# Attention with routed experts: placing of tokens moved to GpSimd, row writing moved to ScalarE

**Profile.** The page is one execution under the profiler, slowest core; times in us unless marked ns, Lnnn a source line. Parts: engine busy times, 40 slices in busy tenths (PEclk is TensorE's granted clock), DMA queues, the critical chain, the costliest instruction groups (busy, mean ns, idle before and its releaser), DMA issues.

```text
span 1073.2 us, 20456 instructions
## 1 busy us (share of the span) xinstructions
PE 1020.2 (95%) x6383; PEld 468.1 (44%) x6383; DVE 896.3 (84%) x2465; ACT 714.9 (67%) x1531; POOL 377.1 (35%) x781
## 2 busy tenths in 40 slices
PE   8899999999999999999999999999999999999970
PEld 4222223333333333333333333333323999999970
DVE  4899888999999998999999999999964877776656
ACT  5057777777777777777777777777778555555534
POOL 8523332222222333222222333232323555543334
PEclk9579999999999999999999999999999999999995
DMA  6612361142225221111111221221014444454426
GB/s 192 174 30 64 81 158 40 39 118 39 40 39 141 61 48 42 42 39 40 40 39 40 57 54 44 42 40 39 6 34 131 163 148 162 156 171 165 162 92 230
DMA packets 56933, 92.37 MB, mean 86 GB/s; under 512 B 12422, under 2 KB 33542, under 8 KB 54518
## 3 DMA queue, kind: packets, MB, share of 16 engines
q1 hardware_dynamic: 50524, 80.68, 27.2%
q0 software_dynamic: 4720, 9.99, 2.9%
q10 hardware_dynamic: 1584, 0.41, 0.2%
HBM read 48.68 MB, written 18.37 MB: 62 GB/s over the span
## 4 chain that ended last, share of the span: by engine, by line
PE 73%; DVE 11%; SPq 6%; POOL 3%; issue 3%; DMA 2%; ACT 1%; ACTq 0%; DVEq 0%; POOLq 0%
PE acc L427 21%; PE score_ps L418 20%; PE block_ps L405 19%; DVE block_max L757 6%; PE score_ps L565 4%; SPq L376 2%; POOL onehot L1162 2%; SPq L378 2%; PE acc L575 1%; PE misc L435 1%; PE block_ps L575 1%; PE block_ps L565 1%; SPq L375 1%; SPq L377 1%; DMA q_mem<-wb 1%
## 5 line engine op out<-in xcount | busy, mean ns | idle before, releaser
L757 DVE TENSOR_REDUCE block_max<-block_ps 128x1 f32<-128x512 f32 x1024 | 660.6, 679 | 64.1 <-PE block_ps L405 56.7
L677 ACT ACTIVATE probs<-score_ps 128x512 f32<-128x512 f32 x1024 | 551.7, 605 | 210.5 <-PE score_ps L418 204.9
L427 PE MATMUL acc<-probs,v_grp 128*9 128x512 f32 x2048 | 268.6, 596 | 0.1
L405 PE MATMUL block_ps<-k_mem,q_mem 72*128 72x512 bf16 x512 | 204.0, 401 | 1.9 <-DVE v_last L738 1.4
L418 PE MATMUL score_ps<-q_mem,k_mem 75*128 75x512 bf16 x512 | 197.5, 386 | 0.0
L405 PE MATMUL block_ps<-spare,q_mem 72*128 72x512 bf16 x512 | 194.5, 380 | 0.0
L418 PE MATMUL score_ps<-q_mem,spare 75*128 75x512 bf16 x512 | 192.9, 382 | 1.5 <-ACT probs L677 0.7
L418 PEld LDWEIGHTS score_ps<-q_mem,spare 75*128 75x128 bf16 x512 | 49.5, 97 | 149.1 <-ACT probs L677 116.7
L418 PEld LDWEIGHTS score_ps<-q_mem,k_mem 75*128 75x128 bf16 x512 | 50.2, 98 | 138.6 <-ACT probs L677 103.7
L1301 POOL DMA_INDIRECT y_disp<-y_s,dest_s x71 | 69.5, 979 | 107.3 <-DVE y_s L1045 102.6
L565 PE MATMUL score_ps<-xT_s,k_mem 128*128 128x128 f32 x760 | 98.1, 277 | 3.1 <-issue 2.9
(11 more groups left out here) (175 smaller groups left out, 1071.2 us busy)
## 6 DMA issues: line engine op xcount, KB each, us to landing
k_mem<-wb SPq DMA_DIRECT2D x48, 324.0 KB
q_mem<-q_dram SPq DMA_DIRECT2D x32, 288.0 KB
k_mem<-k_dram SPq DMA_DIRECT2D x48, 192.0 KB
spare<-k_dram SPq DMA_DIRECT2D x48, 192.0 KB
x_s<-x_disp SPq DMA_DIRECT2D x71, 65.0 KB
spare<-y_disp SPq DMA_DIRECT2D x8, 512.0 KB, 6.9
q_mem<-wb SPq DMA_DIRECT2D x12, 324.0 KB
x_all<-wb SPq DMA_DIRECT2D x11, 324.0 KB
```

What stands on the lines that cost most here:

```text
L405: nc.tensor.matmul(block_ps[:, (u * MAX_BLOCKS + i) % RING, :], q_rows[slot][0:ROWS, q:q + P], k_rows[slot][0:ROWS, h, n * HALF:(n + 1) * ...
L427: ins = nc.tensor.matmul(acc[32 * h:32 * h + VW, :], v_grp[slot][:, kt, h, :], probs[:, kt % 2, h, :], start=(kt == 0), stop=(kt == KT - 1 ...
L677: nc.scalar.activation(probs[:, kt % 2, h, :], score_ps[:, (n * GH + h) % RING, :], ACT.Exp, scale=SCALE).then_inc(s["exp_done"], 1)
L757: nc.vector.tensor_reduce(block_max[:, odd, i % 2, i // 2:i // 2 + 1], block_ps[:, (u * MAX_BLOCKS + i) % RING, :], AX.X, ALU.max).then_in ...
```

**Timings so far.**

| what | value |
|---|---|
| time, median of 3 | 1072.87 us (1070.48 to 1073.25) |
| the profiled execution: time; span | 1074.88 us; 1073.2 us |
| granted TensorE clock, mean | 0.971 |
| busy: TensorE; VectorE; ScalarE; GpSimd | 1020.2; 896.3; 714.9; 377.1 us |
| VectorE, placing of a tile: sum and base; twice the gathered position with its read; reciprocal; product; cast | 155, 166; 2 x (176 + 77); 152; 148; 160 ns |
| VectorE, writing the normalised row | 329 ns |
| ScalarE, an exponential of 128x512; a copy of 128x128 | 605; 261 ns |

**Computes.**

```python
x = layernorm(x + attention(x))              # attention: softmax(q k^T / sqrt(8)) v, then the output projection
logits = x @ Wr + br
pr, idx = top_k(logits, 2)
w = softmax(pr)
y = sum over the two experts e of token t: w * ((silu(x @ W1[e] + b1[e]) * (x @ W2[e] + b2[e])) @ W3[e] + b3[e])
out = layernorm(x + y)
```

**Modification.** The positions, the running bases and the two gates of each tile are computed by GpSimd (`place`), which reads the ranks from a copy in SBUF that ScalarE makes (`keep_ranks`). The sum over the eight experts that one VectorE instruction made is now three halving additions, and the reciprocal is a power. The normalised row is written by ScalarE (`first_norm`) as scale times y plus shift; GpSimd works out the shift in `deviation`. TensorE waits for the copy of the ranks where it waited for the placing.

```diff
@@ -123,7 +123,7 @@
         y1 = sb("y1", [P, 4, HID])
         stats = sb("stats", [P, 4, 6])
         mv = sb("mv", [P, 4, 2])
-        rstd = sb("rstd", [P, 4, 2])
+        rstd = sb("rstd", [P, 4, 4])
         xrow = sb("xrow", [P, 4, TOPK, XW])
         x1T = sb("x1T", [P, 4, HID])
         logits = sb("logits", [P, 4, E])
...
@@ -136,6 +136,7 @@
         pos_e = sb("pos_e", [P, 4, E])
         pos_x = sb("pos_x", [P, 4, TOPK, E])
         pos_f = sb("pos_f", [P, 4, TOPK])
+        ranks = sb("ranks", [P, 4, 2 * E])
         pos_u = sb("pos_u", [P, 8, TOPK], U32)
 
         w1 = sb("w1", [P, E, DFF])
...
@@ -220,8 +221,8 @@
 
         block = ctx.enter_context(nc.Block())
         ROWS_DMAS = 1 + PARTS
-        NORM_STEPS, LN_STEPS, ROUTE_STEPS, CHOOSE_STEPS, PLACE_STEPS, MAX_STEPS = 2, 3, 4, 4, 7, 6
-        FREE = PLACE_STEPS - 1
+        NORM_STEPS, LN_STEPS, ROUTE_STEPS, CHOOSE_STEPS, PLACE_STEPS, MAX_STEPS = 2, 3, 4, 4, 9, 6
+        DEV_STEPS = 4
         ADD_STEPS = 2 + 8
         FFN_LOADS = 2 + E + 3
         LAST_STEPS = (STEPS - 1) % SLOTS + 1
...
@@ -537,7 +538,8 @@
                         max_blocks(plan[kt][4:])
                         scores(u, kt, 3, slot)
                         if kt == 2 and epi:
-                            pe.wait_ge(s["place_steps"], e * PLACE_STEPS + FREE)
+                            if e > 0:
+                                pe.wait_ge(s["ranks_out"], e)
                         if kt == 5 and has_next:
                             if epi:
                                 pe.wait_ge(s["ln_steps"], e * LN_STEPS + 1)
...
@@ -658,6 +660,17 @@
                 act.wait_ge(s["x1T_done"], e + 1)
                 nc.scalar.copy(x1T[:, rr, :], bank[:, 2 * P:3 * P]).then_inc(s["x1T_out"], 1)
 
+            def first_norm(e, rr):
+                act.wait_ge(s["pool_ln"], (e + 1) * DEV_STEPS)
+                if e >= 4:
+                    act.wait_ge(row_sent[rr], e // 4 * TOPK * 16)
+                nc.scalar.activation(xrow[:, rr, 0, 0:HID], y1[:, rr, :], ACT.Identity, scale=rstd[:, rr, 1:2],
+                                     bias=rstd[:, rr, 3:4]).then_inc(s["x1_done"], 1)
+
+            def keep_ranks(e, rr):
+                act.wait_ge(s["ranks_done"], e + 1)
+                nc.scalar.copy(ranks[:, rr, :], misc[:, 392:392 + 2 * E]).then_inc(s["ranks_out"], 1)
+
             for n in range(RING):
                 nc.scalar.activation(warm[:, n:n + 1], pows[:, 0:1], ACT.Exp).then_inc(s["exp_done"], 1)
 
...
@@ -670,6 +683,10 @@
                         if epi and kt == 7:
                             x1_T(e, uu, misc)
                         for h in range(GH):
+                            if epi and (kt, h) == (6, 2):
+                                first_norm(e, uu)
+                            if epi and (kt, h) == (1, 2) and not (first and uu == 0):
+                                keep_ranks(e - 1, (uu - 1) % 4)
                             n = u * KT + kt
                             act.wait_ge(s["score_ready"], n * GH + h + 1)
                             if h == 0 and not (opening and uu == 0 and kt < 2):
...
@@ -696,6 +713,10 @@
                 if not (last and k >= LAST_STEPS - 2):
                     first_weights(j + 2, k % 2)
                 uu, kt = j // KT, j % KT
+                if kt == 0 and uu <= 4:
+                    keep_ranks(LAST + uu - 1, (uu - 1) % 4)
+                if uu < 4 and kt == 5:
+                    first_norm(LAST + uu, uu)
                 if uu < 4 and kt == 3:
                     out_T(LAST + uu, uu, misc)
                 if uu < 4 and kt == 6:
...
@@ -824,33 +837,6 @@
                         st.did(nc.vector.tensor_tensor(gap[:, rr, 0:1], top[:, rr, 1:2], top[:, rr, 0:1], ALU.subtract))
                         st.did(nc.vector.max_index(top_i[:, rr, :], top[:, rr, :], logits[:, rr, :]))
 
-            def place(tiles, part, rows=xrow, at=0):
-
-                st = Steps(dve, s["place_steps"], tiles[0][0] * PLACE_STEPS + FREE + (0, 2, 5)[part] * len(tiles))
-                if part == 0:
-                    for n, (e, rr, bank) in enumerate(tiles):
-                        dve.wait_ge(s["ranks_done"], e + 1)
-                        if n > 0:
-                            st.settle()
-                        st.did(nc.vector.tensor_tensor(pos_e[:, rr, :], bank[:, 392:392 + E], base[:, :], ALU.add))
-                        st.settle()
-                        st.did(nc.vector.tensor_tensor(base[:, :], bank[:, 400:400 + E], base[:, :], ALU.add))
-                elif part == 1:
-                    st.settle()
-                    for e, rr, bank in tiles:
-                        for k in range(TOPK):
-                            st.did(nc.vector.tensor_tensor_reduce(
-                                out=pos_x[:, rr, k, :], in0=onehot[:, rr, k, :], in1=pos_e[:, rr, :], scale=1.0, scalar=0.0,
-                                op0=ALU.mult, op1=ALU.add, accum_out=pos_f[:, rr, k:k + 1]))
-                        dve.wait_ge(s["exp_steps"], tiles[-1][0] * 2 + 2)
-                        st.did(nc.vector.reciprocal(rows[:, rr, 0, HID:HID + 1], gap[:, rr, 2:3]))
-                else:
-                    st.settle()
-                    for e, rr, bank in tiles:
-                        st.did(nc.vector.tensor_tensor(rows[:, rr, 1, HID:HID + 1], gap[:, rr, 1:2], rows[:, rr, 0, HID:HID + 1],
-                                                       ALU.mult))
-                        st.did(nc.vector.tensor_copy(pos_u[:, at + rr, :], pos_f[:, rr, :]))
-
             for c in range(2):
                 split(c)
             dve.wait_ge(s["ld_const"], 6 * 16)
...
@@ -870,10 +856,6 @@
                 if epi and not (first and uu == 0):
                     if kt == 0 and n < 3:
                         route(before, n)
-                    if at in ((1, 2), (1, 3)):
-                        place(before, n - 2)
-                    if at == (2, 0):
-                        place(before, 2)
                 if m == MACROS - 1 and uu == 3:
                     table_part = {(2, 1): 0, (2, 2): 1, (4, 1): 2, (4, 2): 3, (4, 3): 4}.get(at)
                     if table_part is not None:
...
@@ -887,8 +869,6 @@
                         normalise(tile, n)
                     if kt == 5 and n < 3:
                         residual(tile, n)
-                    if at == (6, 1):
-                        first_norm(e, uu, misc, first, e + 1)
 
             def run(m, epi, first, last, opening=False):
                 for uu in range(4):
...
@@ -935,7 +915,7 @@
             def early_table(part):
 
                 if part == 0:
-                    dve.wait_ge(s["place_steps"], (LAST - 1) * PLACE_STEPS + FREE)
+                    dve.wait_ge(s["place_steps"], (LAST - 1) * PLACE_STEPS)
                     count_tiles(0)
                 elif part == 1:
                     tb.did(nc.vector.tensor_copy(cum[:, 0, 4:4 + E], n_tiles[:, :]))
...
@@ -996,9 +976,6 @@
                 uu, kt = j // KT, j % KT
                 e = LAST + uu
                 tile = [(e, uu, misc)]
-                if kt == 0 and uu <= 4:
-                    for part in range(3):
-                        place([(e - 1, (uu - 1) % 4, misc)], part)
                 if uu < 4:
                     if kt == 1 and uu == 0:
                         blank_rows()
...
@@ -1008,13 +985,11 @@
                     if kt == 4:
                         for part in range(3):
                             residual(tile, part)
-                    if kt == 5:
-                        first_norm(e, uu, misc, False, e + 1)
                     if kt == 7:
                         for part in range(3):
                             route(tile, part)
                 if j == PLACED:
-                    dve.wait_ge(s["place_steps"], TILES * PLACE_STEPS + FREE)
+                    dve.wait_ge(s["place_steps"], TILES * PLACE_STEPS)
                     pad.did(nc.vector.tensor_copy(pad_i[:, :], base[0:1, :]))
                 if PLACED < j <= PLACED + 5:
                     late_table(j - PLACED - 1)
...
@@ -1139,13 +1115,17 @@
 
             def deviation(tiles):
                 first, upto = tiles[0][0], tiles[-1][0] + 1
-                st = Steps(pool, s["pool_ln"], first * 2)
+                st = Steps(pool, s["pool_ln"], first * DEV_STEPS)
                 pool.wait_ge(s["ln_steps"], upto * LN_STEPS)
                 for e, rr in tiles:
                     st.did(nc.gpsimd.tensor_scalar(rstd[:, rr, 0:1], mv[:, rr, 1:2], EPS, None, ALU.add))
+                    st.did(nc.gpsimd.tensor_scalar(rstd[:, rr, 2:3], mv[:, rr, 0:1], -1.0, None, ALU.mult))
                 st.settle()
                 for e, rr in tiles:
                     st.did(nc.gpsimd.tensor_tensor(rstd[:, rr, 1:2], rstd[:, rr, 0:1], pows[:, 0:1], ALU.pow))
+                st.settle()
+                for e, rr in tiles:
```

(32 more changed lines are left out.)

**Forecast.** TensorE was taken to set attention's pace (597.04 of 600 us busy), so 0 us there; an expert-part stall of 1 to 2 us, less a few tenths, gave 1073.9 us, range 1070.0 to 1077.5 us.

**After the run.** New time over old: 1.0031, so close to no change.

The changed kernel took 1075.79 us (median of 11 runs, 1073.41 to 1080.29) against 1072.90 us before (11 runs, 1070.48 to 1074.94). The ratio is 1.0031, with a 95% interval of 1.0018 to 1.0044: a small loss, 1.9 to 4.7 us.

What follows compares the result with a forecast made beforehand.

Steps and rivals of the forecast that it cites:

- Attention: no gain from a lighter VectorE: Attention: TensorE does not wait for the 1.24 us placing and 0.33 us row taken from VectorE per tile; sum 0 us.
- The row on ScalarE fits into its slack: Attention: ScalarE's added 0.33 us row per tile fits, as it idles 0.6 to 0.8 us in each key block.
- GpSimd's placing takes 2.9 us: Each tile: eight operations near 0.21 us, one power at 0.57 us and hand-overs of some 0.1 us, about 2.9 us.
- The stall at the last tile: Expert part: VectorE waits for GpSimd's placing before reading the bases, stalling TensorE about 1.1 us, 1 to 2 us in all.
- the table work keeps VectorE from catching up: Expert part, behind the last tile's read: table work stops VectorE catching up at once, taking the 1.1 us to 1 to 2.
- Shorter VectorE steps give back a few tenths: Expert part, the four other tiles: shorter VectorE steps give back a few tenths of a us.

Runs made afterwards that it cites:

- a second timing: The changed kernel, unaltered, timed again against the kernel before on the chip of the next run: 1075.62 us against 1073.69, ratio 1.0012.
- stand-in GpSimd chain: Kernel before plus nine useless GpSimd operations at the last tile, awaited by VectorE before reading the bases: once 1075.19 us, ratio 1.0008; twice 1079.47 us, ratio 1.0054.

**Why the prediction held, and where it was off.**

The forecast was 1073.9 us, a hair slower, most likely within 0.3%. Measured were 1075.79 us and a ratio of 1.0031 (1.0018 to 1.0044), and 1.0012 (1.0000 to 1.0024) in a second timing: slower, first just past the edge of 0.3%, where a chance of 0.20 had been put, then within it. The forecast was a loss of 1.0 us; the two timings have 2.9 and 1.9 us between their medians.

**The main cause.** With the placing on GpSimd, VectorE must wait for it at the last tile, where it reads the running bases for the pad rows and the late step table. Before the change it had just made them itself. The trace after has VectorE idle for 3.98 us there, and TensorE falls 1.33 us behind in the next three expert steps (9.70 us for what took 8.37). With that read put one step later and all else as changed, TensorE lost nothing there and the time was 1074.07 us against 1074.16, ratio 1.0003 (0.9987 to 1.0019). With the placing alone on GpSimd and the row left on VectorE, the loss of TensorE there was 1.36 us and the ratio 1.0022 (1.0005 to 1.0040). With a stand-in GpSimd chain added to the kernel before, run twice in a row, VectorE waited 5.39 us, TensorE lost 4.80 us (3.20 us by the wait, 1.60 us in the steps behind it, partly at half clock) and the ratio was 1.0054 (1.0035 to 1.0074); run once, TensorE lost 1.56 us, and the ratio of 1.0008 (0.9993 to 1.0024) can't be told from none.

**Attention: no gain from a lighter VectorE.** Right in effect. TensorE had 597 of 600 us busy both before and after, and the distance between the second and the last transpose of the cut maxima is 721.61 us before, 721.54 us after, and 721.5 to 721.7 us in all eight traces. So no cost of the longer GpSimd chain shows in attention either: the first scatter of a tile starts 5.0 us after its ranks are counted, 3.5 us before, which is 1.5 us later where 1.7 us was forecast. VectorE's placing of a tile was put at 1.24 us and its operations add up to 1.29; nothing hangs on it. The engine that was freed was not the one waited for. The *Trainium skill*, page "Perfetto Trace Analysis", section "Optimization Strategy", says that the most contended engine may change over a kernel and that one should look for the gaps on that engine within its regime. The traces agree: the 33 us less of busy VectorE over the span bought nothing, and one wait of 4 us in the other regime cost.

**The row on ScalarE fits into its slack.** Right in effect, wrong in size: it was priced at VectorE's 0.33 us and takes 0.49 us on ScalarE. With the row alone moved, the kernel took 1073.99 us against 1074.16, ratio 1.0003 (0.9986 to 1.0021). A copy of the same 128x128 shape takes 0.26 us on ScalarE in the trace before; the row also takes its scale and its bias from SBUF, one per partition. The *Trainium skill*, page "ScalarE: Activation LUTs", section "What ACT_TABLE_LOAD costs", gives about 93 ns more for each such operand on top of 186 ns and 0.833 ns per element, an estimate by that page of 0.48 us for this row; the trace's 0.493 us agrees to 0.02 us.

**GpSimd's placing takes 2.9 us.** Mis-sized by half a microsecond: from the first operation's start to the last one's end it took 2.42 us. The durations were right (on average 0.19 to 0.22 us, and 0.55 for the power); operations that don't depend on each other start before the one ahead has ended, by some 0.05 us, and dependent ones follow after 0.07 to 0.08 us, not 0.1.

**The stall at the last tile.** Right in place and in what waits for what, too large at first, and wrong in why it stays. The first stall was forecast at 1.1 us and was 0.65 us; the placing was half a microsecond shorter than forecast, which is about that difference. VectorE's product did begin at 933.15 us, where 933.1 was forecast, but by luck: the shorter placing is made up by the trace after, which runs 0.60 us later than the trace before at that point (row transposes at 931.18 and 930.58 us). With what follows 1 to 2 us was forecast, and 1.33 us were lost (1.56 us in a second trace).

The reason given for what follows, that the table work keeps VectorE from catching up, does not show. In the next step VectorE has its copy of the rows done at 937.29 us and TensorE takes it up at 937.87; in the one after that, at 940.15 and 940.88 us. TensorE loses 0.46 us in the first of these steps with no wait in its rows. A step of that kind follows a short wait in the trace before too (950.49 to 953.77 us, 3.28 us for 2.79), and why it is longer stays open. The other 0.22 us go with ScalarE's copy of weights, which ends at 938.82 us, just ahead of TensorE's weight load at 938.98 us; with the placing alone moved, that load waited 0.19 us for the copy. And the time is not made good later: a step that waits for nothing takes TensorE 2.79 us in every trace, and from step 36 to the last row transpose the five traces with a stall take 91.0 to 93.4 us, the three without 91.2 to 93.8 us.

The loads were not in the prediction. The result of step 32 came 1.8 us late, SyncE issues the loads of step 38 behind it, and they went out 1.87 us late. TensorE used them 3.9 us after their issue instead of 4.4, so they cost nothing at once, but room was lost.

**Shorter VectorE steps give back a few tenths.** Failed. From the first row transpose of the expert steps to the one issued in step 31, the trace after is 0.4 us shorter, but a second trace of the same kernel is 0.5 us longer there, and the kernel before with only a stand-in chain at the last tile, which has the old VectorE steps, is 0.6 us shorter. Nothing beyond the scatter of single executions shows.

**A wait that the prediction did not see cost nothing.** VectorE also reads the bases for the early table in the last attention unit, and idled 6.18 us there. VectorE has no more maxima to take in that unit, and the step table was there in time: the last transpose of the cut maxima lies ahead of it, and from there to the last weighing of attention both traces have 25.05 us.

**What stays open.** The trace shows 1.3 to 1.6 us lost at the stall; the first timing has 1.9 to 4.7 us, the second 0 to 2.6 us. Both allow about 2 us. Whether the delay of the loads adds another microsecond beyond the stall is not separated: the last row transpose of the two traces of the changed kernel comes 2.7 to 2.8 us later than with the read one step later, all counted from the transpose issued in step 31. But the one trace of the kernel before lies 2.2 us later too and has no such stall, so single traces scatter by as much. The changed kernel and the one with the read a step later were not timed against each other; on one chip and in one timing, the placing alone with the read where the change has it took 2.4 us more (0.7 to 4.0) than with the read a step later and the row moved.

**What to carry to other kernels.**

When work moves to another engine, look for the readers of what it makes, one by one, the rare ones too: 31 of the 32 tiles took a longer chain and nothing was lost by it that the traces show, and the one reader whose wait TensorE had to follow cost what was lost. A second such reader, for the early table, idled VectorE for longer and cost nothing, since TensorE did not need VectorE then. The cure was to move the reader, not the work: one expert step later, the ratio went to 1.0003. Busy time taken off VectorE was worth nothing where TensorE was full; TensorE's 597 of 600 us said so beforehand.

**What the runs showed of the hardware.**

**The clock of the opening scatters, and a span with it.** In the traces TensorE's granted clock falls to 0.50 (1.2 GHz) behind a stretch in which it mostly waited (busy for 2.08 of the 4 us from 28 to 32 us, before) and is still 0.50 at 60 us. It comes back to 1.00 (2.4 GHz) while TensorE is busy without a gap, in the two traces shown here from 52 us on. When it comes back differs. The windows from 60 to 72 us, busy time by engine and then the granted clock, before:

```profile
60.00:64.00 4.00, 4.00 (x15) 0.83 (x13) 2.96 (x5) 2.16 (x4) 0.00 (x0) 0.50 0.05 17
64.00:68.00 4.00, 4.00 (x21) 1.04 (x17) 2.83 (x5) 2.11 (x4) 0.00 (x0) 0.80 0.00 0
68.00:72.00 4.00, 4.00 (x25) 1.32 (x22) 3.88 (x7) 2.30 (x5) 0.00 (x0) 1.00 0.00 0
```

and of the changed kernel with the read one step later:

```profile
60.00:64.00 4.00, 4.00 (x12) 1.03 (x14) 3.52 (x6) 2.39 (x4) 0.00 (x0) 0.50 0.12 33
64.00:68.00 4.00, 4.00 (x15) 1.04 (x8) 2.00 (x4) 1.25 (x3) 0.00 (x0) 0.50 0.00 0
68.00:72.00 4.00, 4.00 (x15) 0.71 (x14) 2.04 (x4) 1.36 (x3) 0.00 (x0) 0.58 0.00 0
```

The first is at full clock by 68 us, the second between 70 and 72 us; its second transpose of the cut maxima comes at 81.01 us instead of 77.92. That is 3.1 us of span made before any of the moved work begins, as large as the effect under study; the timed ratio of that kernel was 1.0003 all the same. In the four traces of kernels with the row on VectorE this point lies at 77.7 to 77.9 us, in the four with the row on ScalarE later: at 78.98 us in the first trace of the changed kernel, at 80.7 to 81.3 us in the others. Chance alone would give this order once in 70 cases; what makes it was not tried. The timings of two of the late ones, 1.0003 each with upper ends of 1.0019 and 1.0021, speak against 3 us in every execution. And the placing alone has an early point (77.73 us) and a ratio of 1.0022, so this is not the loss of the change.

**A gap of 3 us was followed by half the clock.** With the stand-in chain run twice, TensorE idled 3.04 us between two expert steps. The granted clock behind it was 0.50 for some 3 us, eight matmuls took 2.06 us instead of 1.06, and the steps behind the wait lost 1.60 us. Behind gaps of 0.49 us (the changed kernel) and 0.57 us (the chain once) it stayed at 1.00; with the chain once the steps behind lost 0.83 us.

**SyncE's issues are uneven.** The issue of a weight load takes 0.50 us as a rule, and 8 to 12 of the some 70 in each trace take 0.7 to 1.6 us, mostly four to nine steps apart, also in the kernel before (1.37 us at 943.53 us). The time from step 36 to the last row transpose differs by 2.8 us between the eight traces; that these issues are the reason was not tried.
